# A decoder layer on one core: ScalarE rounds the MLP's input rows, and all calls are placed anew

## What was changed

`hidden_round` of VectorE is gone. ScalarE does it in its place: its scaling pass adds the large constant, and a second pass subtracts it and writes bf16. VectorE's bounding and rounding of the ternary weights keeps three passes, but the second now writes bf16 and the third works on bf16 in place. `turn_hidden` and GpSimd's weighing wait for other steps of the down weights in the first batch. The lists of calls of all five engines are placed anew. Counted in the lists, the unread products ahead of the loop fall from 124 to 79 calls' worth, those in a round of the loop rise from 1 to 2, and those behind the loop go from 38 to 37.

```diff
@@ scalar_program
-            se.activation(hid_w[:, t, :], hid_w[:, t, :], ACT.Copy, scale=col[t]["qscale"]).then_inc(h_scaled.sem, 1)
+            se.activation(hid_w[:, t, :], hid_w[:, t, :], ACT.Copy, scale=col[t]["qscale"], bias=MAGIC).then_inc(
+                h_scaled.sem, 1)
+
+        def round_hidden(f, t):
+            se.wait_ge(h_scaled.sem, h_scaled.at(f, t))
+            if f:
+                for k in both:
+                    se.wait_ge(hid_turned[t][k].sem, hid_turned[t][k].at(f - 1))
+            else:
+                se.wait_ge(w_tern[DOWN].sem, w_tern[DOWN].at(0, 2))
+            se.activation(hid_q[:, t, :], hid_w[:, t, :], ACT.Copy, bias=-MAGIC).then_inc(h_quant.sem, 1)
@@ vector_program, ternary weights
-            ve.tensor_scalar(w_chunk(m, k), w_chunk(m, k), MAGIC + 1.0, MAGIC - 1.0, ALU.min, ALU.max).then_inc(
-                w_bound[m].sem, 1)
-            ve.wait_ge(w_bound[m].sem, w_bound[m].at(0, k))
             if m == DOWN and k == 0:
                 for trig in trig_stored:
                     ve.wait_ge(trig.sem, trig.at(1))
-            ve.tensor_scalar(tern_dst[m][:, k, :], w_chunk(m, k), MAGIC, None, ALU.subtract).then_inc(
+            ve.tensor_scalar(tern_dst[m][:, k, :], w_chunk(m, k), MAGIC + 1.0, MAGIC, ALU.min, ALU.subtract).then_inc(
+                w_bound[m].sem, 1)
+            ve.wait_ge(w_bound[m].sem, w_bound[m].at(0, k))
+            ve.tensor_scalar(tern_dst[m][:, k, :], tern_dst[m][:, k, :], -1.0, None, ALU.max).then_inc(
                 w_tern[m].sem, 1)
@@ vector_program
-        def hidden_round(f, t):
-            ve.wait_ge(h_scaled.sem, h_scaled.at(f, t))
-            if f:
-                for k in both:
-                    ve.wait_ge(hid_turned[t][k].sem, hid_turned[t][k].at(f - 1))
-            ve.tensor_scalar(hid_q[:, t, :], hid_w[:, t, :], MAGIC, MAGIC, ALU.add, ALU.subtract).then_inc(
-                h_quant.sem, 1)
@@ scalar_program, in the loop
+            squares(g, 1, 2)
+            set_keys(b)
             scale_hidden(g, 0)
-            set_keys(b)
+            squares(g, 1, 3)
+            round_hidden(g, 0)
             scale_tokens(f)
-            squares(g, 1, 2)
-            squares(g, 1, 3)
             scale_hidden(g, 1)
+            round_hidden(g, 1)
             silu(f, 0, 0)
@@ tensor_program, in the loop
-            spin(f, 6, 1)
+            spin(f, 4, 2)
@@ scalar_program, at the end
+            round_hidden(15, 0)
             scale_hidden(15, 1)
+            round_hidden(15, 1)
```

More of the change, by code:

```diff
@@ L378, in await_stores @@
                 sy.wait_ge(out_stored[t].sem, out_stored[t].at(B - 1))
+        load_x(0)
+        load_small()
+        load_x(1)
         load_columns(0)
-        load_small()
-        load_x(0)
-        load_x(1)
+        load_columns(2)
         load_columns(1)
-        load_columns(2)
         load_x(2)
@@ L388, in sync_program @@
         load_columns(3)
+        load_x(4)
         load_columns(4)
-        load_x(4)
         load_x(5)
+        store_trig(1)
         load_columns(5)
-        load_x(6)
+        load_x(7)
         store_trig(0)
         load_columns(6)
-        store_trig(2)
-        load_x(7)
-        load_queries(0)
+        load_x(6)
+        load_keys(0)
         load_wq()
-        load_weights(GATE, 0)
         load_columns(7)
         load_weights(GATE, 1)
+        load_weights(GATE, 0)
+        load_queries(0)
+        store_trig(5)
+        load_weights(GATE, 2)
+        next_residual(1)
+        store_trig(2)
         load_weights(GATE, 3)
[L404 to L407, removed]
         turn_queries(0, 0)
-        store_trig(1)
         turn_queries(0, 1)
-        next_keys(0)
         load_weights(UP, 0)
         load_weights(UP, 1)
+        next_keys(0)
         load_weights(UP, 2)
@@ L416, in sync_program @@
         next_queries(0)
+        next_residual(0)
+        store_trig(3)
+        load_weights(DOWN, 1)
         load_weights(DOWN, 0)
+        turn_queries(1, 0)
+        store_trig(4)
+        load_weights(DOWN, 2)
+        turn_queries(1, 1)
         store_trig(6)
[L419 to L424, removed]
         load_weights(DOWN, 3)
-        store_trig(5)
         store_trig(7)
         next_queries(1)
-        next_residual(0)
+        next_keys(1)
         next_values(0)
@@ L440, in sync_program @@
         turn_queries(3, 0)
-        turn_hidden(0, 1, 0)
         turn_queries(3, 1)
-        turn_hidden(0, 1, 1)
-        next_keys(3)
-        store(0, 0)
+        turn_hidden(0, 0, 1)
         for i in range(4, B):
             b, w, f, g, h = i, i - 1, i - 2, i - 3, i - 4
+            next_keys(w)
+            next_queries(w)
+            turn_hidden(h, 1, 0)
+            turn_hidden(h, 1, 1)
             store(h, 1)
-            next_queries(w)
+            store(h, 0)
             next_residual(f)
             next_values(f)
+            turn_hidden(g, 0, 1)
+            turn_hidden(g, 0, 0)
             turn_tokens(f)
-            turn_hidden(g, 0, 0)
             turn_queries(b, 0)
             turn_queries(b, 1)
[L456 to L460, removed]
+        turn_hidden(12, 1, 0)
+        turn_hidden(12, 1, 1)
         next_values(14)
         store(12, 1)
+        store(12, 0)
         next_residual(14)
@@ L475, in sync_program @@
         turn_hidden(14, 1, 1)
-        store(14, 1)
+        turn_hidden(15, 0, 0)
+        store(13, 0)
+        store(14, 0)
         turn_hidden(15, 0, 1)
-        store(14, 0)
-        turn_hidden(15, 0, 0)
         turn_hidden(15, 1, 0)
         turn_hidden(15, 1, 1)
+        store(14, 1)
         store(15, 0)
@@ L701, in tensor_program @@
         scores(0, 1)
+        spin(0, 0, 4)
         scores(0, 2)
-        spin(0, 0, 3)
         scores(0, 3)
+        spin(0, 0, 2)
         dens(0, 0)
         dens(0, 1)
+        nums(0, 0)
+        spin(0, 0, 5)
         dens(0, 2)
-        nums(0, 0)
+        nums(0, 1)
         dens(0, 3)
-        nums(0, 1)
         nums(0, 2)
-        spin(0, 0, 4)
         nums(0, 3)
+        spin(0, 0, 3)
         attention_out(0, 0)
         attention_out(0, 1)
-        spin(0, 0, 5)
         queries(1, 0)
@@ L778, in tensor_program @@
         gate_up(1, 0, 1)
+        gate_up(1, 0, 2)
         wkv_keys(2)
-        gate_up(1, 0, 2)
-        spin(1, 6, 4)
         gate_up(1, 0, 3)
+        spin(1, 8, 1)
         scores(3, 0)
+        spin(1, 8, 2)
         down(0, 0, 0)
         scores(3, 1)
+        down(0, 1, 0)
+        scores(3, 2)
         down(0, 0, 1)
-        scores(3, 2)
-        down(0, 1, 0)
         scores(3, 3)
@@ L823, in tensor_program @@
             scores(b, 3)
+        gate_up(13, 1, 0)
+        dens(15, 0)
+        dens(15, 1)
+        dens(15, 2)
         down(12, 1, 1)
-        dens(15, 0)
-        gate_up(13, 1, 0)
-        dens(15, 1)
         nums(15, 0)
-        dens(15, 2)
         dens(15, 3)
@@ L1032, in scalar_program @@
         logs(0, 1)
+        inverses(0, 0)
         sum_weights(UP, 0)
-        inverses(0, 0)
+        inverses(0, 1)
+        sum_weights(UP, 1)
         logs(0, 2)
-        inverses(0, 1)
         logs(0, 3)
@@ L1051, in scalar_program @@
         probs(1, 2)
+        sum_weights(DOWN, 3)
         probs(1, 3)
-        sum_weights(DOWN, 3)
         log_tables(0, 1)
-        logs(1, 0)
         wkv_logs(0, 0)
         wkv_inverses(0, 0)
+        logs(1, 0)
+        wkv_logs(0, 1)
+        wkv_inverses(0, 1)
         inverses(1, 0)
         logs(1, 1)
-        wkv_logs(0, 1)
         inverses(1, 1)
         logs(1, 2)
-        wkv_inverses(0, 1)
         inverses(1, 2)
+        log_tables(1, 0)
         logs(1, 3)
         inverses(1, 3)
+        log_tables(2, 0)
+        set_keys(2)
         scale_tokens(0)
         silu(0, 0, 0)
+        squares(0, 0, 0)
         silu(0, 0, 1)
-        squares(0, 0, 0)
         exps(1)
-        set_keys(2)
+        silu(0, 0, 2)
         squares(0, 0, 1)
-        silu(0, 0, 2)
+        silu(0, 0, 3)
         probs(2, 0)
-        silu(0, 0, 3)
         probs(2, 1)
+        probs(2, 2)
         squares(0, 0, 2)
-        probs(2, 2)
-        squares(0, 0, 3)
[L1081 to L1087, removed]
+        probs(2, 3)
+        log_tables(1, 1)
+        logs(2, 0)
+        wkv_logs(1, 0)
+        logs(2, 1)
+        squares(0, 0, 3)
+        logs(2, 2)
         wkv_inverses(1, 0)
         wkv_logs(1, 1)
-        logs(2, 2)
+        wkv_inverses(1, 1)
+        inverses(2, 0)
         inverses(2, 1)
-        wkv_inverses(1, 1)
-        silu(0, 1, 0)
         inverses(2, 2)
@@ L1096, in scalar_program @@
         inverses(2, 3)
-        set_keys(3)
+        silu(0, 1, 0)
         silu(0, 1, 1)
@@ L1102, in scalar_program @@
         scale_hidden(0, 0)
+        scale_tokens(1)
         silu(0, 1, 3)
-        scale_tokens(1)
+        round_hidden(0, 0)
+        set_keys(3)
         squares(0, 1, 2)
@@ L1110, in scalar_program @@
         scale_hidden(0, 1)
+        exps(2)
         silu(1, 0, 2)
         squares(1, 0, 1)
```

(208 more changed lines are left out.)

190 lines of the change are left out of this document (89 added, 101 removed).

## The program it belongs to

```python
# x: (16, 256, 512) f32; D = 512, I = 2048
x = x + attention(layernorm(x))        # 16 heads, one K/V head, sigmoid windows of 128
x = x + wkv(w, u, layernorm(x), ctx)   # a scan over 256 tokens
x = x + ffn(layernorm(x))

def activation_quant(x):               # one scale per row
    s = 127 / clip(max(abs(x), axis=-1), 1e-5, None)
    return clip(round(x * s), -128, 127) / s
def weight_quant(w):                   # ternary, one scale per matrix
    s = 1.0 / clip(mean(abs(w)), 1e-5, None)
    return clip(round(w * s), -1.0, 1.0) / s
def bit_linear(x, w):
    return activation_quant(x) @ weight_quant(w).T
def ffn(x):
    h = silu(bit_linear(x, w_gate)) * bit_linear(x, w_up)    # rows of 2048
    return bit_linear(rms_norm(h, ln_weight), w_down)
```

## Baseline

| what | value |
|---|---|
| median of 3 runs | 1010.95 us (1007.66 to 1012.41) |
| the profiled execution's own time | 1009.94 us |
| its span in the profile | 1008.4 us |
| mean granted TensorE clock | 0.981 |
| PE busy | 915.4 us (91%) |
| PEld busy | 560.8 us (56%) |
| DVE busy | 859.0 us (85%) |
| ACT busy | 665.2 us (66%) |
| POOL busy | 456.5 us (45%) |
| DMA, mean | 106 GB/s |

### One profiled run, no edit

How to read it: one execution, slowest core, us unless ns; L and a number is a source line. 1 busy time by engine, 2 the same in 40 slices (tenths; PEclk the granted TensorE clock), 3 DMA queues, 4 the chain that set the end, 5 groups by cost and what they waited for, 6 DMA issues and landing times.

```text
span 1008.4 us, 22772 instructions
## 1 busy us (share of the span) xinstructions
PE 915.4 (91%) x8736; PEld 560.8 (56%) x8736; DVE 859.0 (85%) x1551; ACT 665.2 (66%) x1161; POOL 456.5 (45%) x510
## 2 busy tenths in 40 slices
PE   6997989889898989998999898999989998987898
PEld 3456667665564646565555555555555555553454
DVE  4767866788889899898989898989898989898874
ACT  1257362495958686777777777768686859595653
POOL 1202203145363646464646364645545464636452
PEclk9999999989999999999999999999999999999999
DMA  9978360111223332424242322323232232322223
GB/s 365 411 262 335 100 210 2 45 49 32 71 85 81 96 82 90 87 84 91 85 90 87 82 95 65 106 55 89 71 82 90 66 105 72 95 64 73 53 63 84
DMA packets 119388, 107.21 MB, mean 106 GB/s; under 512 B 91792, under 2 KB 94720, under 8 KB 118128
## 3 DMA queue, kind: packets, MB, share of 16 engines
q1 hardware_dynamic: 116320, 100.64, 33.2%
q10 hardware_dynamic: 2336, 2.52, 0.8%
q0 software_dynamic: 624, 2.59, 0.7%
HBM read 65.62 MB, written 10.75 MB: 76 GB/s over the span
## 4 chain that ended last, share of the span: by engine, by line
PE 32%; ACT 20%; POOL 14%; DVE 13%; issue 12%; DMA 2%; SPq 1%; DVEq 0%; POOLq 0%; ACTq 0%
PE bank L557 11%; POOL sums L1832 6%; PE bank L665 6%; PE bank L645 5%; ACT arena L946 5%; PE bank L576 4%; POOL work L1849 4%; PE bank L657 3%; ACT L950 2%; ACT junk L1001 2%; DVE amax L1472 2%; ACT sums L967 2%; POOL sums L1880 2%; DVE junk L1494 1%; DMA work<-work 1%
## 5 line engine op out<-in xcount | busy, mean ns | idle before, releaser
L1849 POOL TENSOR_TENSOR work<-junk,lnw 128x512 f32<-128x512 f32 x128 | 181.9, 1440 | 168.4 <-DVE junk L1494 146.9
L645 PE MATMUL bank<-w_up_gate,qT 128*128 128x512 bf16 x1024 | 240.4, 381 | 14.4 <-DVE junk L1494 7.1
L645 PEld LDWEIGHTS bank<-w_up_gate,qT 128*128 128x128 bf16 x1024 | 95.5, 98 | 129.0 <-DVE junk L1494 13.7
L985 ACT ACTIVATE work<-work,fs 128x2048 f32<-128x2048 f32 x32 | 64.1, 2004 | 112.4 <-DVE fs L1516 112.4
L665 PE MATMUL bank<-w_down,work 128*128 128x512 bf16 x512 | 124.8, 390 | 10.9 <-ACT junk L1001 7.9
L946 ACT ACTIVATE arena<-bank 128x384 f32<-128x384 f32 x256 | 104.9, 496 | 36.7 <-PE bank L576 36.4
L1006 ACT ACTIVATE junk<-junk,deq 128x512 f32<-128x512 f32 x128 | 92.3, 722 | 42.6 <-DVE junk L1494 42.6
L607 PE MATMUL bank<-wo_sb,wide 128*128 128x512 f32 x256 | 114.4, 600 | 2.4 <-DVE wide L1397 2.4
L557 PE MATMUL bank<-wide,wq_sb 128*128 128x256 f32 x512 | 114.3, 381 | 2.4 <-DVE rows L1404 1.8
L1494 DVE TENSOR_TENSOR junk<-bank,junk 128x512 f32<-128x512 f32 x128 | 86.1, 683 | 31.8 <-ACT junk L1001 21.4
L557 PEld LDWEIGHTS bank<-wide,wq_sb 128*128 128x128 f32 x512 | 96.1, 190 | 25.4 <-issue 12.8
(11 more groups left out here) (154 smaller groups left out, 1594.8 us busy)
## 6 DMA issues: line engine op xcount, KB each, us to landing
sums<-in_xT SPq DMA_DIRECT2D x8, 1024.0 KB, 10.7
wide<-in_xT SPq DMA_DIRECT2D x16, 512.0 KB, 3.8
wide<-wide SPq DMA_DIRECT2D x64, 128.0 KB, 2.1
out<-rows SPq DMA_DIRECT2D x32, 256.0 KB, 2.5
rows<-in_x SPq DMA_DIRECT2D x15, 512.0 KB, 3.7
ctx_T<-in_ctxT SPq DMA_DIRECT2D x15, 512.0 KB, 4.5
kv_b<-k_raw SPq DMA_DIRECT2D x64, 96.0 KB, 2.3
work<-in_wgT SPq DMA_DIRECT2D x4, 1024.0 KB, 19.0
```

Of the source, the lines that this page charges most:

```text
L645: last = te.matmul(bank[4 + k % 4][:, :], qT[:, c, t * P:(t + 1) * P], w_up_gate[:, m, c, cols], start=c == 0, stop=c == NC - 1)
L1849: ge.tensor_tensor(hid_w[:, t, cols], hid[:, n % 2, :], lnw[:, cols], op=ALU.mult).then_inc(z_set.sem, 1)
```

## Measured

Run time went down by 1.5%.

The kernel after takes 995.22 us (median of 4 runs, 992.74 to 997.38), the one before 1010.21 us on the same chip (now 4 runs, 1007.66 to 1012.41). The ratio is 0.9849, 95% interval 0.9826 to 0.9872: 1.5% faster. The profiled spans are 992.2 and 1008.4 us.

A forecast was written before the change was run, and what follows sets the result against it. VectorE and TensorE were taken to bound the loop together, tied by a chain through PE, ACT, GpSimd and DVE once per batch. Sum: 1011 - 10 (loop) - 3 (fill) + 1 (tail) = 999 us, range 984 to 1014.

The forecast's parts named there:

- VectorE and TensorE bound the loop: Loop: VectorE 93% and TensorE 92% busy; the period falls by 2.7 us at most, 0.8 us expected, about 10 us overall.
- The price of the move: Loop: VectorE sheds 2.74 us per batch, to about 46.4; ScalarE gains 4.0, to 42.9; TensorE's 48.3 us becomes the floor.
- ScalarE's idle time of 7.0 us per batch: Loop: ScalarE idles 112.4 us before its 32 scaling passes; the new passes stand beside them and should mostly fit there.
- The strongest way to slower: Loop: ScalarE's 4.0 us delay exponentials and probabilities about 1 us per period, about 1022 us; chance of over 0.5% slower 0.15.
- The fill gives 3 us: Fill: a bf16 third pass over the ternary weights and fewer unread products ahead of real ones save 3 us.
- Fewer unread products can cost clock: Fill: granted clock was already 0.92 at 200 to 256 us, so fewer products can also cost clock; no size given.
- The drain costs 1 us: Tail: the last rounding takes 2.0 us in place of 1.37, 1 us more with the hand-over.

## Afterwards

### Why the prediction was right, and where it was not

The kernel after takes 995.22 us in place of 1010.21, a ratio of 0.985. Most of it comes from the loop, whose period (the time from one batch to the next) fell from 52.48 to 51.45 us: 12.4 of the 16.2 us between the profiled spans. The main cause is that two changes were made together. The rounding (2.74 us of VectorE's time per batch) went to ScalarE, and the calls were placed anew, so that ScalarE's second passes, which take the rounding constant off again (3.80 us per batch), stand where they hardly delay the chain of waits.

Neither part alone gave it. With only the rounding moved, in the old order, the kernel took 1053.68 us (ratio 1.042). With the new order and the rounding back on VectorE it took 1026.75 us at the better of two placements (ratio 1.016), and other placements were not tried.

Two kernels in which nobody rounds split the period. Without rounding the old order has a period of 51.97 us (1001.44 us in all) and the new one 51.43 (989.99 us in all): 0.54 us come from the order of everything else. Rounding then costs 0.51 us in the old order on VectorE and 0.02 us in the new order on ScalarE: 0.49 us come from that. Each of these periods is a mean of twelve in one profiled execution, so the two halves are rough. Which of the other moved calls gave the 0.54 us was not tested.

Point by point:

- **VectorE and TensorE bound the loop, so at most 2.7 us of a 52.7 us period can come back, and 0.8 us will.** The number was right, and a little low: it was 1.03 us, 12.4 us over the loop in place of 10. (52.7 us is one period; their mean was 52.48.) That only a part would come was right as well. Leaving the rounding out of the kernel before gave 0.51 us of its 2.74 per period, and in the period from 600 to 660 us the rounding is not in that kernel's chain of waits. But the 0.8 us were all put down to VectorE's relief. Only 0.49 us came by way of the rounding, and the order of the other calls, for which the sum had no term in the loop, gave as much again. That the sum came out near is in part luck.
- **The price of the move.** The second pass was priced like the scaling pass, 2.0 us, and took 1.90. In a period VectorE is now busy 45.8 us (99.75 of 112 us, times 51.45; forecast 46.4) and ScalarE 41.8 us (90.92 of 112; forecast 42.9). TensorE's 48.2 us are nearest to the period, as forecast, and a little more than that, as some of its records are missing. Over the whole span TensorE's share of the chain of waits grew from 32 to 41%, and GpSimd's fell from 14 to 5%.
- **ScalarE's idle time of 7.0 us per batch takes up the new passes.** The outcome was right, but this is the step that failed as put. The same idle time was there with only the rounding moved (110.4 us ahead of the 32 scaling passes), and the period grew by 2.95 us. The idle time lay ahead of each scaling pass, and the new passes come behind it, where ScalarE had work that others waited for. The new order changes that. One of the two squares calls comes ahead of the first half's scaling and the other ahead of its second pass, and the second half's peak and scale are taken earlier on VectorE. In the old order the second half's scaling pass starts 10.25 us behind VectorE's peak over the incoming tokens (617.07 against 606.82 us) and ends just as the gate's first silu starts (618.98), so there is no room behind it. In the new order it starts 7.97 us behind the token peak (552.50 against 544.53), and its second pass ends just as the silu starts (556.35). Those few calls alone, put into the old order, took the period from 55.43 to 52.37 us, though the whole kernel still took 1017.04 us (ratio 1.006), with 7.8 us more in the drain than the kernel before.
- **What the second pass delays in the kernel after.** It is not hidden from the silu. With nobody rounding, the silu starts 10.50 us behind the token peak, as soon as its gate product is there, and in the kernel after 11.82 us behind it. But the next silu waits for a gate product of its own even then (1.04 us). The exponentials behind both start 15.10 us behind the token peak in place of 14.95. Of 1.3 us 0.15 us are left there, and 0.02 us in the period.
- **The strongest way to slower: the passes between the scaling and the silu, 1 us per period.** The mechanism is real, and in the old order it was sized too small: the period grew by 2.95 us, since the first half's second pass delays the second half's scaling by 1.7 us (11.95 us behind the token peak in place of 10.25), and the second half's the silu by 1.9 us more. It did not come about in the kernel after, because its order avoids it.
- **The fill gives 3 us.** It gave 4.6 us up to the third batch's token peak. The third pass over the ternary weights took 694 ns in place of 1227 for the gate and up matrices. The Trainium skill, "VectorE: DVE Perf Modes", section "The perf-mode tier table", has 693 ns for a tensor_scalar over 2048 bf16 values and 1227 ns over fp32, and the trace agrees to 1 ns. For the down matrix the two last passes took 1702 and 969 ns on average, no less than the 1.23 us each of the kernel before. Of 46.9 us for all passes 41.5 are left. Fewer unread products stand in the chain: from the second batch's first scores to its attention output the chain of the kernel before ran through 24.7 us of them (5.34, 4.08, 4.51, 4.95 and 5.81 us), that of the kernel after through 5.6 us, as the first lines below show. Other waits took the place of most: the stretch took 41.2 us in place of 45.3. How the 4.6 us divide between these causes was not tested.
- **Fewer unread products can cost clock.** They did, in places. The windows below show it for the kernel after: TensorE was busy 0.31 of 3.5 us, and in the 5 us behind that the granted clock was 0.50, its lower level of 1.2 GHz. The 32 products of the second batch's queries took 10.08 us, against 7.07 in the kernel before, where unread products ran up to them and the clock was 1.00. The attention output took 9.01 us (clock 0.77) against 6.87 (clock 1.00), with 5.24 us of idle time a little ahead of it. That is 5.2 us in all, a loss inside the fill's net gain. It is at most that, for the chain of the kernel before did not pass through the queries.
- **The drain costs 1 us.** It cost 0.8. There ScalarE's passes are not hidden: leaving the rounding out of the kernel after shortens the drain from 87.3 to 84.1 us, and leaving it out of the kernel before, where VectorE does it, from 86.5 to 84.8 us.

The chain of waits in the fill (start us, us, what), first two of the five stretches of unread products (L657) and the attention output (L607) of the kernel before:

```profile
129.83 5.34 PE bank L657 x16
...
160.66 5.81 PE bank L657 x26
...
167.34 6.87 PE bank L607 x16
```

The same of the kernel after (unread products L658, attention output L608):

```profile
131.83 3.65 PE bank L658 x16
...
136.37 1.92 PE bank L658 x8
...
163.06 9.01 PE bank L608 x16
```

And three stretches of the kernel after (us, busy time of PE, PEld, DVE, ACT and POOL, granted clock, DMA share, GB/s):

```profile
110.00:113.50 3.50, 0.31 (x2) 0.04 (x1) 3.40 (x5) 0.00 (x0) 0.00 (x0) 0.87 0.00 0
113.50:118.50 5.00, 5.00 (x12) 4.01 (x13) 4.90 (x7) 0.00 (x0) 0.00 (x0) 0.50 0.00 0
...
163.00:172.00 9.00, 9.00 (x18) 3.79 (x17) 6.08 (x13) 1.33 (x2) 1.14 (x3) 0.77 0.00 0
```

In the loop of the kernel before, the token peak on VectorE, and the second half's scaling and the silu on ScalarE:

```profile
606.82 1.22 DVE L1472 TENSOR_REDUCE amax<-wide 128x2 f32<-128x1024 f32 x1
617.07 2.00 ACT L985 ACTIVATE work<-work,fs 128x2048 f32<-128x2048 f32 x1 [5.64 <-DVE fs L1516]
618.98 1.24 ACT L1001 ACTIVATE junk<-bank,deq 128x512 f32<-128x512 f32 x2
```

In the loop of the kernel after, ScalarE's timeline, with the token peak of VectorE (L1493) put in at its time:

```profile
543.07 2.00 ACT L986 ACTIVATE work<-work,fs 128x2048 f32<-128x2048 f32 x1 [0.90 <-DVE fs L1537]
544.53 1.22 DVE L1493 TENSOR_REDUCE amax<-wide 128x2 f32<-128x1024 f32 x1
544.98 0.71 ACT L1017 ACTIVATE junk<-junk,deq 128x512 f32<-128x512 f32 x1
...
545.69 1.89 ACT L996 ACTIVATE work<-work 128x2048 bf16<-128x2048 f32 x1
...
552.50 2.00 ACT L986 ACTIVATE work<-work,fs 128x2048 f32<-128x2048 f32 x1 [3.69 <-DVE fs L1537]
554.53 1.91 ACT L996 ACTIVATE work<-work 128x2048 bf16<-128x2048 f32 x1
556.35 1.25 ACT L1012 ACTIVATE junk<-bank,deq 128x512 f32<-128x512 f32 x2
...
559.63 1.55 ACT L1003 ACTIVATE sums<-bank,wkv_s 128x256 f32<-128x256 f32 x4
```

The squares (L1017) now run between the first half's two passes, and the second half's second pass ends as the silu (L1012) starts; the exponentials are L1003. The same in the kernel after with nobody rounding, where the silu is L1007 and the exponentials are L998:

```profile
543.44 1.22 DVE L1478 TENSOR_REDUCE amax<-wide 128x2 f32<-128x1024 f32 x1
553.94 0.69 ACT L1007 ACTIVATE junk<-bank,deq 128x512 f32<-128x512 f32 x1 [0.55 <-PE bank L646]
555.67 0.69 ACT L1007 ACTIVATE junk<-bank,deq 128x512 f32<-128x512 f32 x1 [1.04 <-PE bank L646]
...
558.39 1.55 ACT L998 ACTIVATE sums<-bank,wkv_s 128x256 f32<-128x256 f32 x4
```

### What to carry to other kernels

Idle time of the engine that takes work over is not room by itself: look where in its list the new work would stand, and who waits for what comes behind it. Here the same two passes cost 3.46 us per period in the old order (55.43 us against 51.97 with nobody rounding) and 0.02 us in the new one (51.45 against 51.43). When work moves between engines, move with it the calls that feed it and those that wait behind it, the transfers that share its queue among them, and treat fill and drain apart from the loop, for what is hidden in the loop may stand bare there.

### What was not expected of the hardware

- ScalarE is the dearer engine for this operation: 1901 ns for a pass of 128 x 2048 whose VectorE form, adding and subtracting at once, took 1371. The Trainium skill, "ScalarE: Activation LUTs", section "Rules for kernel authors", says to use VectorE and not ScalarE for adds and multiplies. The trace agrees on the price per instruction. For the whole kernel the measurement decides the other way: it is 1.5% faster with the rounding on the dearer engine and the calls placed for it.
- The transfer queue acts on its list strictly in order here. In the new order with the rounding back on VectorE, a turning transfer waited for rows that VectorE had rounded only at 612.6 us, and the turning transfer behind it, whose tokens had been there since 607.4 us, was issued at 615.3 us. The kernel took 1133.99 us, and 1026.75 us with the first half's rounding placed earlier.
